# Selective-scan network on eight cores: six halves of a C product move from GpSimd to VectorE

## The chip, the cores and the metric

The kernel runs on one Trainium2 chip, on 8 of its cores. Two cores share each of the four images of the batch: both compute the two scan layers for the whole image, and from the attention stages on each of them finishes its own half of the tokens. Nothing is exchanged between cores. The metric is the device time in microseconds (us) of the slowest core.

## What is computed

The input is x of shape (4, 64, 32, 32). Two layers of a selective scan come first, then four smaller stages (a spatially varying convolution, an attention, a mixture of experts, an additive attention, a lattice mixture). The change touches only the scan of the two layers, which for each of four directions k, each of 128 channels and each of 16 states runs along the 1024 positions of the image:

```
def step(h, inp):
    ut, dt, bt, ct = inp
    dA = jnp.exp(dt[..., None] * A)
    h = dA * h + dt[..., None] * bt[:, :, None, :] * ut[..., None]
    y = jnp.sum(h * ct[:, :, None, :], axis=-1)
    return (h, y)
...
y = out_y[:, 0] + out_y[:, 2][..., ::-1] + ...   # the four directions are added up
```

Per state there are thus five pieces of work on 128 x 1024 elements: the decay exp(dt*A), the drive dt*u*B, the scan itself, the product with C, and the sum over states and directions.

## The kernel before

**Tiling.** A scan instruction works on a tile of 128 partitions by 1024 positions, which holds 64 channels of two states. A *unit* is one such tile, and a *pair* is the two units (dh = 0 and dh = 1, the lower and the upper 64 channels) of the same two states. A direction has 8 pairs, a layer 32 pairs (j = 0 to 31, four directions in a row), the two layers 64 pairs. The loops go over `TURNED`, the even j; one pass handles pair j and pair j + 1, and is called a *turn* here. There are 16 turns in a layer. Everything is written by hand, engine by engine, with semaphores between them. Nothing is planned by a scheduler.

**One turn, engine by engine.**
- VectorE (DVE) runs four scans (L1138): the even pair into `prod`, the odd pair into `state`. Then it multiplies the odd pair by C in place (L1147, `times_c`), with C spread over the partitions in the PSUM tile `P_c`. In before it does both halves of the odd pair, except in the pairs of `SHARED_PAIRS`, where it does half 0 alone.
- GpSimd (POOL) multiplies the even pair by C in place (L609), with C in one of three SBUF slots, then forms the drives of pair j + 3 (L592, into `fourth` for half 0 and `nrm` for half 1). Between these two drives it does half 1 of pair j + 1 in the pairs of `SHARED_PAIRS` (L600, `half_times_c`). Once per direction, in the turn j % 8 == 4, it first forms dt*u of the next direction (L578, `delta_u`).
- ScalarE (ACT) makes the four decays (L811: into `P_m` and `P_b` for the odd pair, into `spare` for the even pair) and, in 16 small instructions (L788), the drive of the next even pair in transposed form, in `fourth` (turned_drive).
- TensorE (PE) transposes that drive into `P_m` and `P_b` (L1578, 8 and 8 matmuls), folds the odd pair and then the even pair into the sum `P_y` (`add_up`, L1462, 8 matmuls of 512 columns each), and spreads the next C into `P_c`. The next turn's scan of the odd pair into `state` waits for the sum of the odd pair of this turn (`sums_to`).
- SyncE (SP) issues the loads of B and C rows into the three slots in the order of `row_loads()`. Load n waits until load n - 3 has been used, by GpSimd. In the same queue stand the copies that prepare the next direction: L498 (low time steps, into `lqhk`), L507 and L518 (low and high dt*u, `soft`), L512 (high time steps, `delta`). L507 comes after the load of B of the first odd pair of the new direction, L512 behind it. In layer 0 a piece of 240 KB of later weights follows each of 16 loads (L526).

**The pairs that matter.** `SHARED_PAIRS` holds in before the odd pairs 11, 19 and 27 of each layer, in the turns j = 10, 18 and 26, six in all. The turns j = 10 and j = 18 are also in ScalarE's list `late = j in (4, MS + 2, 2 * MS + 2)`, where all of the 16 scalings come after a decay (4 between the two decays of the odd pair, 12 after them); in other turns 6 of them come before the first one. PE waits ahead of the sum of a shared pair for GpSimd's half (L1669, the semaphore `shared_half`), and the slot that held its C is free only after that.

Of the kernel before, what the change touches and what calls it, by code (L numbers as in the profile page):

```python
# [31 lines left out]
MS = NS // 2  # L32
# [18 lines left out]
BLOCKS = (1, 3, 2, 0)  # L51
FOLDED = HALF + 256
TURNED = tuple(range(0, PAIRS, 2))
SHARED_PAIRS = tuple(j + 1 for j in TURNED if j >= MS and j % MS == 2)


def row_loads():

    yield "B", 1
    for j in TURNED:  # L60
        yield "C", j
        if j + 3 < PAIRS:
            yield "B", j + 3
        if j + 1 in SHARED_PAIRS:
            yield "C", j + 1
# [6 lines left out]
def nth_unit(n):  # L72

    pair, dh = divmod(n, 2)
    t, j = divmod(pair, PAIRS)
    return t * PAIRS + j // 2 * 2 + dh + 1
# [65 lines left out]
def program(nc, x, entry_w, layer_w, shared_w, pick_w, select_w, out):  # L142

    ctx = ExitStack()
    with ctx:
# [6 lines left out]
        def flag(name, per=1):  # L152
            return Flag(ctx.enter_context(nc.semaphore(name)), per)
# [195 lines left out]
        pool_multiplied = flag("pool_multiplied", PAIRS // 2)  # L349
        shared_half = flag("shared_half", len(SHARED_PAIRS))  # L350

# [19 lines left out]
        def used(load):  # L371
# [4 lines left out]
            if kind == "B":  # L376
                return drive_out.sem, nth_unit(2 * pair + 1)
            if j in SHARED_PAIRS:
                return shared_half.sem, nth_shared(t, j)
            return pool_multiplied.sem, nth_pair(pair)  # L380

        def nth_shared(t, j):

            return shared_half.at(t, SHARED_PAIRS.index(j) + 1)

# [165 lines left out]
        def _(pool):  # L551
            nc.gpsimd.memset(zeros[:], 0.0).then_inc(cleared.sem, 1)
            nc.gpsimd.memset(padded[:], 0.0).then_inc(cleared.sem, 1)
            for t in range(LAYERS):
# [26 lines left out]
                def drive(j, dh):  # L581

                    pair, kk = t * PAIRS + j, j // MS
                    load = load_of(t, "B", j)
                    n = 2 * pair + dh
                    if dh == 0:
                        pool.wait_ge(*landed(load))
                    if j % MS == 1:
                        pool.wait_ge(*spread(t, kk, dh, of_du=True))
                    if pair >= 2:  # L590
                        pool.wait_ge(scanned.sem, n - 3)
                    nc.gpsimd.tensor_tensor(drives_of[dh], (du_high if dh else du_low)[:, kk % 2, :],  # L592
                                            slots[load % 3], ALU.mult).then_inc(drive_out.sem, 1)

                def half_times_c(j):

                    pair, load = t * PAIRS + j, load_of(t, "C", j)
                    pool.wait_ge(*landed(load))
                    pool.wait_ge(scanned.sem, 2 * pair + 2)
                    nc.gpsimd.tensor_tensor(place(pair, 1), place(pair, 1), slots[load % 3],  # L600
                                            ALU.mult).then_inc(shared_half.sem, 1)
# [39 lines left out]
                for j in TURNED:  # L641
# [4 lines left out]
                    if j + 3 < PAIRS:  # L646
                        drive(j + 3, 0)
                        if j + 1 in SHARED_PAIRS:
                            half_times_c(j + 1)
# [385 lines left out]
        def _(dve):  # L1035
            for t in range(LAYERS):
# [105 lines left out]
                def times_c(pair, dh, part=slice(None)):  # L1142

                    dve.wait_ge(scanned.sem, 2 * pair + dh + 1)
                    dve.wait_ge(c_mm.sem, nth_pair(pair))
                    to = place(pair, dh)[:, part]
                    return nc.vector.tensor_tensor(to, to, P_c[:, part], ALU.mult)  # L1147

                first, end = t * PAIRS, (t + 1) * PAIRS
                for j in TURNED:  # L1150
# [7 lines left out]
                    for dh in range(2):  # L1158
                        scan(back, first + j + 1, dh)
                    shares = j + 1 in SHARED_PAIRS  # L1160
                    times_c(first + j + 1, 0).then_inc(multiplied.sem, 2 if shares else 1)
# [960 lines left out]
```

## Time and profile before

| what | us |
|---|---|
| median of 3 runs | 668.57 (667.1 to 668.61) |
| the profiled execution | 670.5 |
| span of its slowest core (core 1), first to last instruction | 668.5 |
| spans of the other seven cores | 660.6 to 665.2 |
| DVE busy on core 1 | 531.7 (80%) |
| PE busy | 552.2 (83%) |
| ACT busy | 489.8 (73%) |
| POOL busy | 388.2 (58%) |

The profile shows one execution, that of its slowest core in detail. Its span is 2.0 us less than the time of the same execution, and that time is 1.9 us above the median. The scan loop of layer 0 lies between about 33 and 224 us, that of layer 1 between about 257 and 441 us. A row of the timeline gives the start and the duration of an instruction, and in brackets how long its engine had been idle before it, and which instruction released it.

### The profile page before, as it was taken

The page shows a single profiled execution, that of the slowest core. Times are in us where ns is not written, and L with a number is a line of the kernel's source. Part 1 is how long each engine was busy: PE and PEld are TensorE (multiplying, and loading weights), DVE is VectorE, ACT ScalarE, POOL GpSimd, SP SyncE. Part 2 cuts the span into 40 slices and gives each one's busy share as a digit, 9 for nine tenths or more (in the row PEclk, how much of TensorE's full clock was granted, in tenths as well). Part 3 has the DMA queues.
Part 4 walks back from the last instruction along what each step waited for, and adds up shares of the span by engine and source line. Part 5 has one row for each costly group of instructions (what it writes and reads, how often), then busy time and mean ns, then how long its engine had stood idle before and what let it go on. Part 6 is the DMA issues. An engine that isn't in the chain of part 4 may idle for free.

```text
span 668.5 us, 7628 instructions; the slowest of 8 cores (660.6 to 668.5 us)
## 1 busy us (share of the span) xinstructions
PE 552.2 (83%) x2621; PEld 285.8 (43%) x2621; DVE 531.7 (80%) x562; ACT 489.8 (73%) x873; POOL 388.2 (58%) x192
## 2 busy tenths in 40 slices
PE   8978786857778886888778687898899998888986
PEld 3534334334333233443334343334598733333463
DVE  2789998897999667999999999975542755889755
ACT  4988978687886389978788989632366654999962
POOL 2799979789999148999898998913053000000000
PEclk9978988876898999887888889898989799989999
DMA  7057876965732004455294474200000120000000
GB/s 230 17 142 167 197 147 157 214 147 139 185 104 63 1 0 110 125 150 142 73 222 123 115 187 101 74 0 1 0 1 1 50 110 0 1 1 1 1 1 9
DMA packets 18966, 58.64 MB, mean 88 GB/s; under 512 B 3400, under 2 KB 6088, under 8 KB 18800
## 3 DMA queue, kind: packets, MB, share of 16 engines
q1 hardware_dynamic: 18928, 58.16, 35.1%
q8 instruction: 21, 0.34, 0.2%
q14 instruction: 17, 0.14, 0.1%
HBM read 47.49 MB, written 1.21 MB: 73 GB/s over the span
## 4 chain that ended last, share of the span: by engine, by line
PE 27%; ACT 23%; DVE 8%; issue 2%; POOL 2%; DVEq 0%; ACTq 0%; POOLq 0%
ACT fourth L788 8%; PE P_y L1462 5%; PE P_m L1578 3%; DVE prod L1138 3%; PE P_b L1578 2%; PE P_y L1826 2%; ACT P_m L811 2%; ACT delta L1009 2%; ACT P_b L811 2%; ACT soft L1009 2%; ACT spare L1009 2%; ACT fourth L1009 1%; PE P_b L1854 1%; PE P_y L1473 1%; PE P_m L1817 1%
## 5 line engine op out<-in xcount | busy, mean ns | idle before, releaser
L788 ACT ACTIVATE fourth<-padded,b_turned 128x128 f32<-128x128 f32 x464 | 142.9, 388 | 11.0 <-PE P_b L1578 11.0
L609 POOL TENSOR_TENSOR prod<-prod,spare 128x1024 f32<-128x1024 f32 x42 | 98.4, 2362 | 6.2 <-DVE prod L1138 6.1
L1578 PE MATMUL P_m<-shared_weights,fourth 128*128 128x128 f32 x256 | 45.0, 332 | 55.6 <-ACT fourth L788 55.6
L1462 PE MATMUL P_y<-state,shared_weights 128*64 128x512 f32 x288 | 80.4, 680 | 12.5 <-POOL state L600 5.8
L1138 DVE TENSOR_TENSOR_SCAN prod<-spare,P_m 128x1024 f32<-128x1024 f32 x32 | 73.0, 2280 | 13.0 <-ACT spare L811 9.1
L1138 DVE TENSOR_TENSOR_SCAN state<-P_m,fourth 128x1024 f32<-128x1024 f32 x32 | 72.8, 2275 | 9.3 <-PE P_y L1462 4.8
L1138 DVE TENSOR_TENSOR_SCAN prod<-spare,P_b 128x1024 f32<-128x1024 f32 x32 | 72.3, 2260 | 2.8 <-ACT spare L811 2.8
L1578 PEld LDWEIGHTS P_m<-shared_weights,fourth 128*128 128x128 f32 x256 | 36.1, 170 | 83.3 <-ACT fourth L788 75.3
L1462 PE MATMUL P_y<-prod,shared_weights 128*64 128x512 f32 x288 | 70.5, 606 | 0.0
L1138 DVE TENSOR_TENSOR_SCAN state<-P_b,nrm 128x1024 f32<-128x1024 f32 x30 | 68.1, 2269 | 1.0 <-POOL nrm L592 0.6
L1147 DVE TENSOR_TENSOR state<-state,P_c 128x1024 f32<-128x1024 f32 (+1 forms) x60 | 67.7, 1167 | 0.2 <-PE P_c L1462 0.2
L811 ACT ACTIVATE P_m<-lqhk,A_neg 128x1024 f32<-128x1024 f32 x32 | 35.6, 1111 | 25.0 <-DVE prod L1138 24.9
L609 POOL TENSOR_TENSOR prod<-prod,fourth 128x1024 f32<-128x1024 f32 x22 | 51.4, 2354 | 3.6 <-DVE prod L1138 3.6
L592 POOL TENSOR_TENSOR fourth<-soft,spare 128x1024 f32<-128x1024 f32 x20 | 47.4, 2370 | 2.2 <-issue 1.6
L592 POOL TENSOR_TENSOR nrm<-soft,spare 128x1024 f32<-128x1024 f32 x20 | 47.3, 2367 | 0.8 <-DMA soft<-soft 0.6
L1578 PE MATMUL P_b<-shared_weights,fourth 128*128 128x128 f32 x256 | 45.7, 338 | 0.8 <-DVE state L1138 0.6
L811 ACT ACTIVATE spare<-delta,A_neg 128x1024 f32<-128x1024 f32 x34 | 38.8, 1141 | 6.8 <-DMA delta<-delta 4.6
L1462 PEld LDWEIGHTS P_y<-state,shared_weights 128*64 128x64 f32 x288 | 20.1, 154 | 48.4 <-issue 38.2
L1578 PEld LDWEIGHTS P_b<-shared_weights,fourth 128*128 128x128 f32 x256 | 39.5, 177 | 2.4 <-DVE state L1138 2.3
L1462 PEld LDWEIGHTS P_y<-prod,shared_weights 128*64 128x64 f32 x288 | 21.3, 142 | 43.4 <-issue 43.1
L811 ACT ACTIVATE spare<-lqhk,A_neg 128x1024 f32<-128x1024 f32 x32 | 36.5, 1141 | 0.0
L692 ACT ACTIVATE spare<-P_m 128x256 f32<-128x256 f32 (+2 forms) x14 | 5.7, 415 | 41.4 <-PE P_m L1722 21.5
(345 smaller groups left out, 1128.5 us busy)
## 6 DMA issues: line engine op xcount, KB each, us to landing
spare<-bc_store SPq DMA_DIRECT2D x94, 256.0 KB, 4.4
fourth<-bc_store SPq DMA_DIRECT2D x46, 256.0 KB, 4.3
soft<-soft SPq DMA_DIRECT2D x18, 256.0 KB, 5.3
shared_weights<-in_shared_w SPq DMA_DIRECT2D x15, 239.5 KB, 6.5
lqhk<-delta SPq DMA_DIRECT2D x12, 256.0 KB, 6.3
delta<-gate_store SPq DMA_DIRECT2D x4, 512.0 KB, 6.3
delta<-delta SPq DMA_DIRECT2D x6, 256.0 KB, 6.2
delta<-in_pick_w SPq DMA_DIRECT2D x1, 1024.0 KB, 10.4
```

The source lines that it names most:

```text
L592: nc.gpsimd.tensor_tensor(drives_of[dh], (du_high if dh else du_low)[:, kk % 2, :], slots[load % 3], ALU.mult).then_inc(drive_out.sem, 1)
L609: last = nc.gpsimd.tensor_tensor(place(pair, dh), place(pair, dh), slots[load % 3], ALU.mult)
L788: last = nc.scalar.activation(to, du, ACT.Identity, scale=b_turned[:, kk // 2, n:n + 1])
L811: nc.scalar.activation((kept_decays if kept else spread_decays)[dh], step_high[:, kk, :] if dh else step_low[:, kk % 2, :], ACT.Exp, scale ...
L1009: nc.scalar.activation(sums[g % 4][:, :, 0:N], sums[g % 4][:, :, 0:N], ACT.Tanh).then_inc(pair_tanh.sem, 1)
L1138: nc.vector.tensor_tensor_scan(place(pair, dh)[:, back], decay[:, back], drive[:, back], 0.0, ALU.mult, ALU.add).then_inc(scanned.sem, 1)
L1147: return nc.vector.tensor_tensor(to, to, P_c[:, part], ALU.mult)
L1462: return nc.tensor.matmul(out[:, part], lhsT, rhs[:, part], start=start, stop=stop)
L1473: nc.tensor.matmul(P[:, HALF:HALF + 256], sw("center128"), SW[:, 0:256], start=True, stop=True)
L1578: last = nc.tensor.transpose((P_m, P_b)[dh][:, b * 128:b * 128 + 128], turned_drive[:, dh, b * 128:b * 128 + 128], sw("ident"))
L1817: last = nc.tensor.transpose(P_m[:, j * 128:j * 128 + 128], expd[:, n % 2, j * 128:j * 128 + 128], sw("ident"))
L1826: last = nc.tensor.matmul(P_y[:, n * 128:n * 128 + 128], g_one[:, j, :], expd_T[:, n % 2, j * 128:j * 128 + 128], start=j == 0, stop=j == ...
```

## The change

The tuple of shared pairs becomes empty. VectorE then forms both halves of the C product of all 32 odd pairs of a layer. GpSimd's six L600 instructions are gone; so are six loads of C rows (two DMAs of 256 KB each) and PE's six waits on `shared_half`.

```
-SHARED_PAIRS = tuple(j + 1 for j in TURNED if j >= MS and j % MS == 2)
+SHARED_PAIRS = ()
```

VectorE, layer 0, the end of turn j = 8 and the whole of turn j = 10, before:

```order
L1147 TENSOR_TENSOR state<-state,P_c 128x1024 x2
L1138 SCALAR_TENSOR_TENSOR prod<-spare,P_m 128x1024
L1138 SCALAR_TENSOR_TENSOR prod<-spare,P_b 128x1024
L1138 SCALAR_TENSOR_TENSOR state<-P_m,fourth 128x1024
L1138 SCALAR_TENSOR_TENSOR state<-P_b,nrm 128x1024
L1147 TENSOR_TENSOR state<-state,P_c 128x1024
```

and now:

```order
L1147 TENSOR_TENSOR state<-state,P_c 128x1024 x2
L1138 SCALAR_TENSOR_TENSOR prod<-spare,P_m 128x1024
L1138 SCALAR_TENSOR_TENSOR prod<-spare,P_b 128x1024
L1138 SCALAR_TENSOR_TENSOR state<-P_m,fourth 128x1024
L1138 SCALAR_TENSOR_TENSOR state<-P_b,nrm 128x1024
L1147 TENSOR_TENSOR state<-state,P_c 128x1024 x2
```

The turn ends with two products, as the turns without a shared pair did already.

GpSimd, layer 0, turns j = 10 and 12, before:

```order
L609 TENSOR_TENSOR prod<-prod,fourth 128x1024 x2
L592 TENSOR_TENSOR fourth<-soft,spare 128x1024
L600 TENSOR_TENSOR state<-state,spare 128x1024
L592 TENSOR_TENSOR nrm<-soft,spare 128x1024
L578 TENSOR_TENSOR soft<-delta,u_col 128x1024
L609 TENSOR_TENSOR prod<-prod,fourth 128x1024 x2
```

and now:

```order
L609 TENSOR_TENSOR prod<-prod,fourth 128x1024 x2
L592 TENSOR_TENSOR fourth<-soft,spare 128x1024
L592 TENSOR_TENSOR nrm<-soft,spare 128x1024
L578 TENSOR_TENSOR soft<-delta,u_col 128x1024
L609 TENSOR_TENSOR prod<-prod,spare 128x1024 x2
```

The second drive of pair 13, `delta_u` and the products of pair 12 each move up by one instruction; pair 12's C comes in another slot, as the slots go round by the number of the load.

SyncE, layer 0, from the load of C of pair 12 in before (in the change the same load comes one place earlier, since that of pair 11 ahead of it is gone) to the copies for the third direction, before:

```order
L488 DMA fourth<-bc_store 64x1024 x2
L526 DMA shared_weights<-in_shared_w 128x479
L488 DMA spare<-bc_store 64x1024 x2
L526 DMA shared_weights<-in_shared_w 128x479
L488 DMA spare<-bc_store 64x1024 x2
L526 DMA shared_weights<-in_shared_w 128x479
L498 DMA lqhk<-delta 64x1024 x2
L488 DMA fourth<-bc_store 64x1024 x2
L526 DMA shared_weights<-in_shared_w 128x479
L507 DMA soft<-soft 64x1024 x2
L512 DMA delta<-delta 64x1024
```

and now:

```order
L488 DMA spare<-bc_store 64x1024 x2
L526 DMA shared_weights<-in_shared_w 128x479
L488 DMA fourth<-bc_store 64x1024 x2
L526 DMA shared_weights<-in_shared_w 128x479
L488 DMA spare<-bc_store 64x1024 x2
L526 DMA shared_weights<-in_shared_w 128x479
L498 DMA lqhk<-delta 64x1024 x2
L488 DMA spare<-bc_store 64x1024 x2
L526 DMA shared_weights<-in_shared_w 128x479
L507 DMA soft<-soft 64x1024 x2
L512 DMA delta<-delta 64x1024
```

The order is the same, and each load waits for the load three places before it, which is now another one: C of pair 12 waits for the use of B of pair 11 instead of C of pair 10, B of pair 15 for C of pair 10 instead of B of pair 13, and C of pair 14 for B of pair 13 instead of C of pair 11.

## Rows read from the trace of the kernel before

**Rows 1.** Spans and granted clock of two of the cores.

```profile
core 1: 668.5 us, clock 0.918
core 5: 665.2 us, clock 0.928
```

**Rows 2.** Groups by line: xcount | busy us, mean ns | idle before, releaser.

```profile
L1147 DVE TENSOR_TENSOR state<-state,P_c 128x1024 f32<-128x1024 f32 (+1 forms) x60 | 67.7, 1167 | 0.2 <-PE P_c L1462 0.2
...
L600 POOL TENSOR_TENSOR state<-state,spare 128x1024 f32<-128x1024 f32 x6 | 14.2, 2359 | 0.0
```

**Rows 3.** Timeline, DVE: start, us, instruction; turns j = 6 and 8 begin.

```profile
71.85 2.28 DVE L1138 TENSOR_TENSOR_SCAN prod<-spare,P_m 128x1024 f32<-128x1024 f32 x1
...
82.83 2.27 DVE L1138 TENSOR_TENSOR_SCAN prod<-spare,P_m 128x1024 f32<-128x1024 f32 x1
```

**Rows 4.** Timeline, DVE, layer 0: turns j = 10, 12 and 14 begin.

```profile
94.30 2.28 DVE L1138 TENSOR_TENSOR_SCAN prod<-spare,P_m 128x1024 f32<-128x1024 f32 x1
...
105.59 2.29 DVE L1138 TENSOR_TENSOR_SCAN prod<-spare,P_m 128x1024 f32<-128x1024 f32 x1 [1.36 <-ACT spare L811]
...
110.54 2.29 DVE L1138 TENSOR_TENSOR_SCAN state<-P_m,fourth 128x1024 f32<-128x1024 f32 x1 [0.48 <-PE P_y L1462]
...
117.17 2.28 DVE L1138 TENSOR_TENSOR_SCAN prod<-spare,P_m 128x1024 f32<-128x1024 f32 x1
```

**Rows 5.** Timeline, DVE, layer 0: turns j = 18, 20 and 22 begin.

```profile
143.34 2.28 DVE L1138 TENSOR_TENSOR_SCAN prod<-spare,P_m 128x1024 f32<-128x1024 f32 x1
...
154.65 2.29 DVE L1138 TENSOR_TENSOR_SCAN prod<-spare,P_m 128x1024 f32<-128x1024 f32 x1 [1.37 <-ACT spare L811]
...
161.32 2.29 DVE L1138 TENSOR_TENSOR_SCAN state<-P_m,fourth 128x1024 f32<-128x1024 f32 x1 [2.21 <-PE P_y L1462]
...
167.96 2.28 DVE L1138 TENSOR_TENSOR_SCAN prod<-spare,P_m 128x1024 f32<-128x1024 f32 x1
```

**Rows 6.** Timeline, DVE: starts of j = 26, 28, 30, then 28, 30.

```profile
189.92 2.27 DVE L1138 TENSOR_TENSOR_SCAN prod<-spare,P_m 128x1024 f32<-128x1024 f32 x1
...
199.76 2.28 DVE L1138 TENSOR_TENSOR_SCAN prod<-spare,P_m 128x1024 f32<-128x1024 f32 x1
...
212.29 2.28 DVE L1138 TENSOR_TENSOR_SCAN prod<-spare,P_m 128x1024 f32<-128x1024 f32 x1
...
417.77 2.28 DVE L1138 TENSOR_TENSOR_SCAN prod<-spare,P_m 128x1024 f32<-128x1024 f32 x1
...
429.27 2.28 DVE L1138 TENSOR_TENSOR_SCAN prod<-spare,P_m 128x1024 f32<-128x1024 f32 x1
```

**Rows 7.** Timeline, PE: transposes, and the sums that follow shared pairs.

```profile
103.53 1.97 PE L1578 MATMUL P_m<-shared_weights,fourth 128*128 128x128 f32 x8 [3.73 <-ACT fourth L788]
...
154.34 1.92 PE L1578 MATMUL P_b<-shared_weights,fourth 128*128 128x128 f32 x8
157.50 3.68 PE L1462 MATMUL P_y<-state,shared_weights 128*64 128x512 f32 x8 [1.24 <-POOL state L600]
...
201.83 3.68 PE L1462 MATMUL P_y<-state,shared_weights 128*64 128x512 f32 x8 [1.26 <-POOL state L600]
```

**Rows 8.** Timeline, ACT: first decay of pair 21.

```profile
158.06 1.10 ACT L811 ACTIVATE P_m<-lqhk,A_neg 128x1024 f32<-128x1024 f32 x1
```

**Rows 9.** Timeline, layer 0, turn j = 16, the change of direction, DVE.

```profile
128.15 2.27 DVE L1138 TENSOR_TENSOR_SCAN prod<-spare,P_m 128x1024 f32<-128x1024 f32 x1
133.22 2.29 DVE L1138 TENSOR_TENSOR_SCAN prod<-spare,P_b 128x1024 f32<-128x1024 f32 x1 [2.79 <-ACT spare L811]
...
138.89 2.29 DVE L1138 TENSOR_TENSOR_SCAN state<-P_b,nrm 128x1024 f32<-128x1024 f32 x1 [0.62 <-POOL nrm L592]
```

**Rows 10.** Timeline, POOL: products of pair 12, second drive of pair 17.

```profile
112.94 4.66 POOL L609 TENSOR_TENSOR prod<-prod,fourth 128x1024 f32<-128x1024 f32 x2
...
136.46 2.35 POOL L592 TENSOR_TENSOR nrm<-soft,fourth 128x1024 f32<-128x1024 f32 x1 [3.79 <-DMA soft<-soft]
```

**Rows 11.** Timeline, SP: the copy L507 for the third direction is issued.

```profile
119.48 1.44 SPq L507 DMA_DIRECT2D soft<-soft  x2
```

## The prediction

> **What bounds the kernel now.** I read four views. First the cores: the time is that of core 1, which is 3.3 us longer than the next one [rows 1]. The timeline of VectorE comes next, since all of the change lies in the scan loop. There VectorE works almost without a gap, and a turn without a stall takes 10.98 us from start to start (71.85 to 82.83) [rows 3]. Four scans and two products fill that to the last tenth. So VectorE sets the pace, and the first thought is that more work on it is more time. Then I looked at every turn of before that is longer than 10.98 us, and at what released VectorE there. Last come PE, ACT, POOL and SP around those places, for who is late in its turn.
>
> A turn with a shared pair saves VectorE one product of 1167 ns, and costs GpSimd an instruction of 2359 ns [rows 2]. The question is whether the shorter turn reaches the next one's start. In two of the six it does, j = 26 of each layer: 189.92 to 199.76 is 9.84 us in layer 0 [rows 6], and that of layer 1 repeats it. In the other four it doesn't. Turn j = 10 of layer 0 takes 94.30 to 105.59, 11.29 us, with 1.36 us of idle time at its end [rows 4]; j = 18 takes 143.34 to 154.65, 11.31 us, with 1.37 us of idle [rows 5]. The two of layer 1 repeat the pattern (11.12 and 11.08 us, 1.20 and 1.15 us idle).
>
> **The added products.** Six of them, 1.14 us each by the turns (10.98 less 9.84).
> - In turns j = 10 and 18, four products: what the next scan waits for is ready only at about 11.3 us of the turn. The row names ACT's decay, but the drive is there later still: PE's transposes into `P_m` start at 103.53, when ACT's sixteenth scaling is done, and take 1.97 us, to 105.50 [rows 7]; the scan starts at 105.59 [rows 4]. This chain starts from the first scan of the turn and doesn't pass the product, so the product runs inside the idle time. Cost 0. If that cover were gone, each would cost its 1.14 us.
> - In turns j = 26, two products, with no idle time to cover them: + 2 x 1.14 = +2.3 us.
>
> **The turns after.** GpSimd's half of the shared pair ends late, PE waits for it ahead of the sum of the odd pair, and VectorE's next odd scan waits for that sum. Both halves from VectorE are there at 10.98 us of the turn, before PE has finished its transposes or within 0.5 us after.
> - j = 12, layer 0: 105.59 to 117.17 is 11.58 us. The scan at 110.54 waited 0.48 us for PE [rows 4]. With the sum early that wait goes, and nothing in the trace stands right behind it: -0.5 us.
> - j = 20, layer 0: 154.65 to 167.96 is 13.31 us, with 2.21 us of waiting up to 161.32 [rows 5]. PE waited 1.24 us for GpSimd, then its sum took 3.68 us [rows 7]. Now it can begin when the transposes end, 154.34 + 1.92 = 156.26. At worst it takes the same 3.68 us, to 159.94, and the scan comes 1.4 us earlier; with the shorter sum that most turns show, ACT's decay is last, 158.06 + 1.10 = 159.16 [rows 8], and the scan comes 2.1 us earlier. I take -2.1, since in layer 0's j = 12 PE didn't need the longer one either; -1.4 stays in the range.
> - j = 28, layer 0: 199.76 to 212.29 is 12.53 us [rows 6], again after a PE wait of 1.26 us and a sum of 3.68 us [rows 7]. Both products end at 189.92 + 10.98 = 200.90, the sum even at 3.68 us by 204.7, and the odd scan is due at 200.90 + 4.40 = 205.30. So the turn is clean: 10.98 less 12.53 = -1.55 us.
> - j = 28, layer 1: 417.77 to 429.27, the last two rows of the group, is 11.50 us [rows 6]: -0.5 us.
> - j = 12 and 20 of layer 1 are within 0.25 us of a clean turn: 0.
>
> Sum: -0.5 - 2.1 - 1.55 - 0.5 = -4.65 us, between -3.9 and -4.9.
>
> **The change of direction in layer 0.** Turn j = 16 takes 128.15 to 143.34, 15.19 us, 4.2 us over a clean one. VectorE waits 2.79 us for a decay whose input is a DMA, and later for the second drive, which GpSimd could only start at 136.46, when its DMA had landed [rows 9, 10]. Those DMAs stand in SP's queue behind loads that wait for GpSimd. Without L600 GpSimd starts the products of pair 12 at 110.6 instead of 112.94 [rows 10], as drive and `delta_u` ahead of them move up by 2.35 us. The copy L507 at 119.48 [rows 11] stands behind a load that waits for these products, so it moves up by 2.35 us. The step copy L498, ahead of it in the queue, moves up by more: C of pair 14 no longer waits behind a load that waits for L600 and the drive after it. With unchanged times to landing the second drive starts at 134.1 and ends where VectorE can scan at 136.5 instead of 138.89 [rows 9]. Of these 2.4 us, 0.5 is the earlier start already counted at j = 12: -1.9 us for this term. The step copies, earlier by more, should no longer come last. The bounds: 0, if DMA times scatter by more than this, and -4.2, if all of the excess goes because the queue is less crowded. I take -3.0, between what the shift alone gives and the floor, since 0.5 MB of transfers ahead of these copies are gone too. The other changes of direction have next to no excess, and get nothing.
>
> **What a page says against it.** The rows say that VectorE has no idle time in most turns, and that six instructions are added to it. The Trainium skill (Perfetto Trace Analysis, "Optimizing Scalar/DVE Operations") advises to offload work from a saturated VectorE to ScalarE or even GpSimd, and adds that the two share a read port, so that between them it might not help. By its first half this change is the wrong way round, and the sum would be that of the first rival below; by the rows, the offload bought time in two of six turns. For its second half the trace of before shows no cost: VectorE's product reads one input from PSUM and takes 1167 ns while GpSimd runs.
>
> **The sum.** +2.3 - 4.65 - 3.0 = -5.35 us for core 1, 670.5 to 665.1. The median lies 1.9 us under the profiled execution, so 668.57 - 5.35 = 663.2. The slowest core counts: core 5 is 3.3 us shorter [rows 1], and a core that loses less than 2 us would take over. For that I give back half a microsecond: **663.8 us**.
>
> **The rivals.**
> - *VectorE is the bound and pays everything.* The idle time at the ends of turns j = 10 and 18 would be of a kind that moves with VectorE, for instance if the chain through ACT and PE only fitted in before because of the shorter turn. Then six products cost 6 x 1.14 = +6.8 us, and with nothing returned the time is 675.4; with the sum's waits returned (-4.65), 670.7, just slower, and that is the time I give the case. It decides as soon as the transposes into `P_m` end before 10.98 us of the turn; in before they end at 11.2 [rows 4, 7]. The profile speaks for it only in the two turns j = 26. 7%.
> - *The waits go, the direction change stays.* DMA landing times scatter, and turn j = 16 keeps its 4.2 us. Then +2.3 - 4.65 = -2.35: 666.2. For it speaks that this turn has 4.2 us of excess and the same turn in layer 1 none with the same instructions, so it is DMA luck in part. 17%.
> - *The clock, not GpSimd, makes the sum late.* PE has been idle for 3 us and more before the transposes [rows 7], and that stays. If its sums stay at 3.68 us throughout, and clock losses appear in other turns, half of the waits remain: +2.3 - 2.3 and nothing or one microsecond of the direction change: 668.1. 13%.
> - *The change doesn't do what it says.* The order of both engines shows that it does; under 1%.
>
> **How the numbers follow.** The forecast with its neighbours (661 to 666) has 62%. The range 660.5 to 667.8 takes in the bounds: all of the 4.2 us and the larger returns give 661.7, and a microsecond of scatter of the slowest core lies on that; the second rival is inside, and half of the third. A measurement of this kernel can tell about 0.3%, 2 us, from no change: faster means under 666.56. The forecast's 62% and most of the second rival (666.2 is near the edge, 11 of 17) make 0.74 faster; the rest of it and the third rival 0.19 same; the first rival 0.07 slower.
>
> **What would show it.** L1147 x66 and no L600 on the page. Turns j = 10 and 18 still 11.1 to 11.3 us, with 0.2 to 0.3 us of idle in place of 1.2 to 1.4; turns j = 26 at 10.98. In turn j = 20 of layer 0 no wait over 0.9 us for PE, and PE's sum beginning right behind the transposes. L507 issued 2.3 us earlier against the turn, L498 by more, and turn j = 16 at 12 to 13.5 us. The prediction is wrong if turns j = 10 and 18 grow past 11.4 us, or if PE waits for VectorE's second product where it had waited for GpSimd. It is wrong too if turn j = 16 stays at 15 us.

## The result and the profile after

| | before | after |
|---|---|---|
| time, median of 20 runs of each, taken in turn on the same chips | 668.16 us | 665.57 us |
| ratio after/before, 95% interval | | 0.9966 [0.9957, 0.9975] |
| mean core span (mean of all eight cores; before: the 22 runs taken beside experiments 1, 2, 3 and 5) | 663.2 us | 661.3 us |
| profiled execution: time, and span of its slowest core | 670.5, 668.5 (core 1) | 666.34, 664.6 (core 3) |
| core 1 in the profiled execution | 668.5 us | 660.8 us |

The change makes the kernel faster by 0.34%, 2.6 us by the medians beside each other and 3.0 us against the median of the first three runs. The forecast was 4.8 us, to 663.8; the measured time lies inside its range, and the gain is about half of what was forecast. The mean core span, the plain average of the eight cores' spans, fell by only 1.9 us. Ratios and mean core spans, here and below, are of executions outside the chip's slower state, and where a profile shows one die (four cores) in it, the cores of the other are read.

The page of after, its head and its groups:

```profile
span 664.6 us, 7610 instructions; the slowest of 8 cores (659.7 to 664.6 us)
...
PE 559.7 (84%) x2621; PEld 285.4 (43%) x2621; DVE 537.2 (81%) x568; ACT 489.9 (74%) x873; POOL 374.5 (56%) x186
...
L1147 DVE TENSOR_TENSOR state<-state,P_c 128x1024 f32<-128x1024 f32 (+1 forms) x66 | 74.6, 1172 | 1.0 <-PE P_c L1462 1.0
```

L1147 is there 66 times instead of 60, and L600 is gone [rows 2]. VectorE is busy 6.9 us longer in L1147 (74.6 against 67.7), and the kernel is faster. One product still takes 1.17 us.

The cores of after:

```profile
core 1: 660.8 us, clock 0.938
core 2: 661.3 us, clock 0.898
core 3: 664.6 us, clock 0.898
...
core 7: 659.7 us, clock 0.937
```

Core 1 lost 7.7 us, and another core is now the last [rows 1]. So the forecast's own core gained even more than its sum, and the kernel less.

VectorE of after, core 1, timeline (start, us, instruction), the starts of turns j = 10, 12, 14 and what lies in between, then turn j = 16 and the starts of 18, 20, 22, 26, 28, 30:

```profile
93.67 2.28 DVE L1138 TENSOR_TENSOR_SCAN prod<-spare,P_m 128x1024 f32<-128x1024 f32 x1
...
102.41 2.32 DVE L1147 TENSOR_TENSOR state<-state,P_c 128x1024 f32<-128x1024 f32 x2
104.97 2.29 DVE L1138 TENSOR_TENSOR_SCAN prod<-spare,P_m 128x1024 f32<-128x1024 f32 x1 [0.24 <-ACT spare L811]
...
109.48 2.29 DVE L1138 TENSOR_TENSOR_SCAN state<-P_m,fourth 128x1024 f32<-128x1024 f32 x1
...
116.14 2.28 DVE L1138 TENSOR_TENSOR_SCAN prod<-spare,P_m 128x1024 f32<-128x1024 f32 x1
...
127.12 2.28 DVE L1138 TENSOR_TENSOR_SCAN prod<-spare,P_m 128x1024 f32<-128x1024 f32 x1
...
134.94 2.29 DVE L1138 TENSOR_TENSOR_SCAN state<-P_b,nrm 128x1024 f32<-128x1024 f32 x1 [1.18 <-issue]
...
139.39 2.28 DVE L1138 TENSOR_TENSOR_SCAN prod<-spare,P_m 128x1024 f32<-128x1024 f32 x1
...
150.38 2.27 DVE L1138 TENSOR_TENSOR_SCAN prod<-spare,P_m 128x1024 f32<-128x1024 f32 x1
...
161.35 2.27 DVE L1138 TENSOR_TENSOR_SCAN prod<-spare,P_m 128x1024 f32<-128x1024 f32 x1
...
183.31 2.27 DVE L1138 TENSOR_TENSOR_SCAN prod<-spare,P_m 128x1024 f32<-128x1024 f32 x1
194.30 2.27 DVE L1138 TENSOR_TENSOR_SCAN prod<-spare,P_m 128x1024 f32<-128x1024 f32 x1
205.28 2.27 DVE L1138 TENSOR_TENSOR_SCAN prod<-spare,P_m 128x1024 f32<-128x1024 f32 x1
```

Turn j = 10 is 11.30 us long, as before (11.29), with both products in it: the 1.36 us of idle time [rows 4] has shrunk to 0.24. Turn 12 is 11.17 us (before 11.58), turn 16 is 12.27 (15.19) [rows 9], turn 20 is 10.97 (13.31) [rows 5], turn 26 is 10.99 (9.84) and turn 28 is 10.98 (12.53) [rows 6].

That is one core. The same turn lengths, read from VectorE's timeline of every core of a profiled execution and averaged over the eight:

```
us, mean of 8 cores       j=10   12     16     18     20     26     28
layer 0 before            11.04  11.66  13.41  11.14  13.17   9.85  11.71
layer 0 after             11.11  11.04  11.40  11.06  11.10  10.98  10.98
layer 0 after, repeated   11.06  11.04  11.16  11.05  11.06  10.98  10.98
layer 1 before            10.83  11.22  11.27  11.00  11.21   9.85  11.09
layer 1 after             11.15  11.16  11.07  11.14  11.15  10.98  10.98

us, mean of 8 cores   ahead   scan of layer 0   between   scan of layer 1   behind it
before                33.01   176.01            44.55     171.11            239.12
after                 32.85   172.25            44.73     171.76            240.30
after, repeated       32.74   171.84            44.57     171.18            240.41
```

("After, repeated" is the run `again` below. A scan is counted from the start of turn 0 to the start of turn 30.) The second block splits the core span: -0.2 us ahead, -3.8 in layer 0, +0.2 between, +0.6 in layer 1, +1.2 behind the scan, together -1.9 us, as much as the timed runs gave. GpSimd and SyncE of core 1 show how layer 0 got it, first the products of pair 12 and the second drive of pair 17:

```profile
109.89 4.69 POOL L609 TENSOR_TENSOR prod<-prod,spare 128x1024 f32<-128x1024 f32 x2
...
132.51 2.35 POOL L592 TENSOR_TENSOR nrm<-soft,spare 128x1024 f32<-128x1024 f32 x1 [4.30 <-DMA soft<-soft]
```

SyncE's queue, with the copy L498 of before first:

```profile
114.17 1.19 SPq L498 DMA_DIRECT2D lqhk<-delta  x2
```

and now:

```profile
109.41 1.10 SPq L498 DMA_DIRECT2D lqhk<-delta  x2
...
116.47 1.10 SPq L507 DMA_DIRECT2D soft<-soft  x2
```

Against the start of turn j = 10 (94.30 before, 93.67 now) the copy L507 goes out at 22.80 instead of 25.18 us, 2.4 earlier (2.35 was forecast). L498 goes out at 15.74 instead of 19.87, 4.1 earlier ("by more" was forecast). The drive starts at 38.84 instead of 42.16, 3.3 earlier [rows 10, 11]. It still waits for its DMA, now 4.30 us.

### The profile page after: what moved, and what is told of

It reads as the page before. It is cut to its first block, busy times and chain, and to the rows that moved or that the text cites. A ratio compares the mean times of both kernels' runs of the same rounds, so it can differ in the third digit from the quotient of the medians.

```text
span 664.6 us, 7610 instructions; the slowest of 8 cores (659.7 to 664.6 us)
## 1 busy us (share of the span) xinstructions
PE 559.7 (84%) x2621; PEld 285.4 (43%) x2621; DVE 537.2 (81%) x568; ACT 489.9 (74%) x873; POOL 374.5 (56%) x186
## 4 chain that ended last, share of the span: by engine, by line
PE 28%; ACT 24%; DVE 8%; issue 2%; POOL 1%; DVEq 0%; ACTq 0%
ACT fourth L788 8%; PE P_y L1462 4%; PE P_b L1578 3%; DVE prod L1138 3%; PE P_m L1578 3%; PE P_y L1826 2%; ACT P_b L811 2%; ACT P_m L811 2%; ACT delta L1009 2%; ACT soft L1009 2%; ACT spare L1009 2%; ACT fourth L1009 2%; PE P_b L1854 1%; PE P_m L1817 1%; PE P_c L1854 1%
## 5 line engine op out<-in xcount | busy, mean ns | idle before, releaser
L609 POOL TENSOR_TENSOR prod<-prod,spare 128x1024 f32<-128x1024 f32 x44 | 103.1, 2362 | 15.2 <-DVE prod L1138 15.2
L1462 PE MATMUL P_y<-state,shared_weights 128*64 128x512 f32 x288 | 82.1, 694 | 7.7 <-DVE state L1147 6.7
L1578 PE MATMUL P_m<-shared_weights,fourth 128*128 128x128 f32 x256 | 43.0, 322 | 49.3 <-ACT fourth L788 49.2
L1147 DVE TENSOR_TENSOR state<-state,P_c 128x1024 f32<-128x1024 f32 (+1 forms) x66 | 74.6, 1172 | 1.0 <-PE P_c L1462 1.0
L1462 PE MATMUL P_y<-prod,shared_weights 128*64 128x512 f32 x288 | 75.1, 642 | 0.0
L1578 PEld LDWEIGHTS P_m<-shared_weights,fourth 128*128 128x128 f32 x256 | 33.9, 162 | 79.1 <-ACT fourth L788 73.0
L592 POOL TENSOR_TENSOR nrm<-soft,spare 128x1024 f32<-128x1024 f32 x21 | 49.6, 2362 | 5.5 <-DMA soft<-soft 5.5
L592 POOL TENSOR_TENSOR fourth<-soft,spare 128x1024 f32<-128x1024 f32 x21 | 49.7, 2368 | 2.6 <-issue 1.6
L609 POOL TENSOR_TENSOR prod<-prod,fourth 128x1024 f32<-128x1024 f32 x20 | 46.8, 2357 | 4.4 <-DVE prod L1138 4.4
```

The source lines that it names most:

```text
L609: last = nc.gpsimd.tensor_tensor(place(pair, dh), place(pair, dh), slots[load % 3], ALU.mult)
L1462: return nc.tensor.matmul(out[:, part], lhsT, rhs[:, part], start=start, stop=stop)
L1578: last = nc.tensor.transpose((P_m, P_b)[dh][:, b * 128:b * 128 + 128], turned_drive[:, dh, b * 128:b * 128 + 128], sw("ident"))
```

## The experiments

Each time below is a ratio to the kernel before on the same chip, with its 95% interval.

**1. Is the product free in turns j = 10 and 18?** From the changed kernel:

```
-times_c(first + j + 1, 0).then_inc(multiplied.sem, 2 if shares else 1)
-if j + 2 < PAIRS and not shares:
+times_c(first + j + 1, 0).then_inc(multiplied.sem, 2 if j in (10, 18) else 1)
+if j in (10, 18):
+    dve.wait_ge(scanned.sem, 2 * (first + j + 1) + 2)
+elif j + 2 < PAIRS and not shares:
```

> The changed kernel, with half 1 of the product with C left out in pairs 11 and 19 of both layers (nobody forms it, so part of the output is not computed). Theory (the product is hidden): turns j = 10 and 18 wait at their ends for the transposed drive, which does not depend on the product, so they stay as in the changed kernel, 11.0 to 11.3 us, and the ratio to the kernel before stays at 0.9966. Rival (VectorE pays every product): each of the four turns gets 1.1 us shorter, 4.5 us in all, ratio 0.990.

Measured: 0.9963 [0.9945, 0.9982], beside the change's 0.9966. VectorE, core 1, timeline, and the transposes that it waited for (their line numbers are shifted by 2):

```profile
103.82 1.19 DVE L1147 TENSOR_TENSOR state<-state,P_c 128x1024 f32<-128x1024 f32 x1
106.49 2.29 DVE L1138 TENSOR_TENSOR_SCAN prod<-spare,P_m 128x1024 f32<-128x1024 f32 x1 [1.48 <-ACT spare L811]
...
104.32 1.97 PE L1580 MATMUL P_m<-shared_weights,fourth 128*128 128x128 f32 x8 [3.73 <-ACT fourth L788]
```

With the product left out (nobody forms it, so part of the output is missing) 1.48 us of idle time are back, and the turn is 11.41 us long. The means of cores 0 to 3 are 11.18 and 11.12 us for j = 10 and 18 of layer 0, no shorter than with the product. The first rival (VectorE pays everything, 4.5 us here) is out.

But the product isn't free on every core. Core 3 of the same execution, transposes and next scan; its turn began at 93.73:

```profile
102.97 1.09 PE L1580 MATMUL P_m<-shared_weights,fourth 128*128 128x128 f32 x8 [3.62 <-ACT fourth L788]
...
104.27 2.29 DVE L1138 TENSOR_TENSOR_SCAN prod<-spare,P_m 128x1024 f32<-128x1024 f32 x1 [0.60 <-PE P_m L1580]
```

This turn is 10.54 us long. The transposes start 9.2 us into these turns on every core of before, of after and of this run, and take between 1.09 us (the full clock) and 1.97 us (the lower one). With 1.97 us they end at 11.2 us, and the product is hidden; with 1.09 us they end at 10.3 us, and the product is what holds the turn at 10.98. Before had 11 of these 32 turns (four per core) under 10.95 us, down to 10.42; after has none. In after, VectorE could have started 0.09 us behind the end of the transposes; what is missing from there to 10.98 us, averaged over the cores and added up over the four turns, is 0.6 us. That is an estimate of what the four products cost per core, where the forecast had 0. The mean core span, 660.1 us here against 661.3 of the change, leaves room for that, but 5 runs of another set don't measure it.

**2. The exchange between VectorE and PE alone.** From the kernel before: VectorE forms the product, PE doesn't wait, and GpSimd does an equal instruction on other data in the same place, so that its queue and the loads stay as they were.

```
-nc.gpsimd.tensor_tensor(place(pair, 1), place(pair, 1), slots[load % 3],
+nc.gpsimd.tensor_tensor(x_parts[:].rearrange("p a b -> p (a b)"), zgate[:], slots[load % 3],
...
-shares = j + 1 in SHARED_PAIRS
+shares = False
...
-if j + 1 in SHARED_PAIRS:
-    pe.wait_ge(shared_half.sem, nth_shared(t, j + 1))
```

> The kernel before in everything but the product: VectorE forms both halves, GpSimd keeps an instruction of the same size at the same place (from the gate and the loaded slot into a tile that nobody reads yet), SP keeps its six loads, PE no longer waits for GpSimd's half. Theory: the sums of turns j = 20 (2.1 us), 12 (0.6) and 28 (0.8) come back, the two products of j = 26 cost 2.3, and turn j = 16 of layer 0 stays long, 13.4 us as a mean over the cores: net -1.2 us, ratio 0.998. Rival (the whole gain lies in the product's move): turn j = 16 shortens too, ratio 0.9966.

Measured: 1.0022 [0.9996, 1.0049]. Turn j = 20 of layer 0 does fall, 13.17 to 11.21 us, and j = 28 to 10.98, but j = 26 costs 1.13 us in each layer and turn 16 stays at 13.21. The turns came out as expected, and the mean core span of the profiled execution is 1.2 us lower (662.5 against 663.8), but the expected ratio of 0.998 lies outside the interval: in the timed runs the mean core span is 663.9 against 663.2. Taking the product from GpSimd's hands into VectorE's buys nothing measurable by itself: the waits that go pay for the products. What the change gains must come from the two things held fast here, GpSimd's time and the loads.

**3, 4. Which of the two, GpSimd's time or the loads?** From the changed kernel, a filler at L600's places, and no loads:

```
+if j in (10, 18, 26):
+    nc.gpsimd.tensor_tensor(x_parts[:].rearrange("p a b -> p (a b)"), zgate[:], zgate[:], ALU.mult)
```

> The changed kernel (no loads for the shared pairs), with an instruction of 2.36 us that nobody waits for put on GpSimd at the places of its six old halves. Theory (GpSimd's time moves the copies): L507 is issued 2.3 us later against the turn than in the changed kernel, turn j = 16 of layer 0 is long again, 13 us as a mean over the cores against 11.4, ratio 0.998 to 0.999. Rival (the loads that are gone from the queue do it): turn j = 16 stays at 11.4 us and the ratio at 0.9966.

The filler was meant to take 2.36 us as L600 did, but it reads one tile instead of two different ones, and took 1.89 (POOL, core 1):

```profile
104.39 1.89 POOL L651 TENSOR_TENSOR x_parts<-zgate 128x1024 fp32r<-128x1024 f32 x1
```

And the loads kept, GpSimd giving the slot free with an instruction of one column (0.1 us). The lines are against the kernel before; as in experiment 2, VectorE forms both halves and PE doesn't wait:

```
-nc.gpsimd.tensor_tensor(place(pair, 1), place(pair, 1), slots[load % 3],
-                        ALU.mult).then_inc(shared_half.sem, 1)
+nc.gpsimd.memset(x_parts[:, 0, 0:1].bitcast(F32), 0.0).then_inc(shared_half.sem, 1)
```

> The changed kernel with the six loads of C rows kept in SP's queue and in the slots, and GpSimd releasing each slot with an instruction of one column in place of its 2.36 us. Together with the two kernels before it this closes a square: loads and GpSimd's time kept (turn j = 16 of layer 0 measured 13.2 us as a mean over the cores), time alone kept (12.5), neither (the changed kernel, 11.4). Theory (both count, about half each): turn j = 16 at 12.2 us, ratio 0.998. Rival A (the loads alone count): 12.9 us or more, ratio 1.000. Rival B (GpSimd's time alone counts): 11.4 us, ratio 0.9966.

The four corners, all with VectorE forming both halves; the last is the changed kernel, in both of its sets of runs:

```
GpSimd's time  loads   kernel         ratio                     turn 16, layer 0, mean   mean core span
2.36 us        kept    only_product   1.0022 [0.9996, 1.0049]   13.21                    663.9
1.89 us        gone    pool_busy      0.9991 [0.9960, 1.0022]   12.46                    662.3
0.1 us         kept    loads_kept     0.9974 [0.9950, 0.9998]   11.91                    662.1
gone           gone    after          0.9966 [0.9957, 0.9975]   11.40                    661.3
gone           gone    again          0.9953 [0.9936, 0.9971]   11.16                    661.5
```

The row that shows it is the second scan of the odd pair in turn 16, VectorE, core 1, with both kept (its line numbers are shifted by 3):

```profile
134.02 2.29 DVE L1141 TENSOR_TENSOR_SCAN state<-P_b,nrm 128x1024 f32<-128x1024 f32 x1 [0.91 <-POOL nrm L592]
```

With the loads kept, the same scan (line numbers shifted by 1):

```profile
134.91 2.29 DVE L1139 TENSOR_TENSOR_SCAN state<-P_b,nrm 128x1024 f32<-128x1024 f32 x1 [0.67 <-POOL nrm L592]
```

By turn 16 both halves are together worth 1.8 to 2.05 us of these means. GpSimd's time accounts for 1.3 of it with the loads kept (13.21 to 11.91). The loads account for 0.5 to 0.75 with the time gone (11.91 to 11.40 or 11.16). The step from 13.21 to 12.46 is not the loads alone, as the filler was shorter by 0.5 us. Each mean is of one execution, and single cores scatter: between 10.98 and 15.44 us in before, 10.99 and 14.36 in `pool_busy`, 10.98 and 12.65 in `loads_kept`. So the share of the loads is weakly measured, and the sum of both well: the seven other profiled kernels that have neither ahead of this turn are at 11.0 to 11.5 us, and the three that have both (before, `only_product`, `share11_19`) at 12.65 to 13.4. The intervals of the ratios overlap between neighbours, but the ends are apart, 1.0022 from 0.9966 and from 0.9953. The second rival (turn 16 is luck of the DMAs and stays) is out: at the mean of eight cores the turn follows the two causes.

**5, 6. Pair by pair.** From the changed kernel, only pair 27 shared:

```
-SHARED_PAIRS = ()
+SHARED_PAIRS = (27,)
```

> The changed kernel, but pair 27 of each layer shared as before. Theory: turn j = 26 is 9.85 us again in both layers (-2.3 us), turn j = 28 goes back to 11.7 us in layer 0 and 11.1 in layer 1 as means over the cores (+0.8): net -1.4 us against the changed kernel, ratio to the kernel before 0.9945. Rival (the slowest core always is one whose turn j = 28 takes 12.5 us): net -0.7 us or nothing, ratio 0.9955 to 0.9966.

And only pairs 11 and 19:

```
-SHARED_PAIRS = ()
+SHARED_PAIRS = (11, 19)
```

> The changed kernel, but pairs 11 and 19 of each layer shared as before, pair 27 not. Theory (in turns j = 10 and 18 VectorE's product was hidden, so sharing them only costs): turns j = 10 and 18 keep 11.0 to 11.3 us, turn j = 20 of layer 0 is 13.2 us again, j = 12 11.6, j = 16 13.4: 4 to 5 us more than the changed kernel, ratio 1.003. Rival (each shared half saves VectorE its 1.1 us, as one would count from busy time): 4.5 us less, ratio 0.990.

Measured: 0.9955 [0.9940, 0.9970] with pair 27 shared, 1.0021 [0.9994, 1.0048] with 11 and 19. All of the gain is in pairs 11 and 19. Pair 27 was shared at a small profit by the mean core span, 659.7 us with it against 661.3 and 661.5 without; the time of the slowest core doesn't show it (0.9955 against 0.9966 and 0.9953), as the expectation's rival said. Its turn is 9.85 us and the next one 11.56 in layer 0 and 11.20 in layer 1: 1.13 us won twice, 0.58 and 0.22 given back. VectorE with pairs 11 and 19 shared, core 3, in turn 20:

```profile
152.90 2.29 DVE L1138 TENSOR_TENSOR_SCAN prod<-spare,P_m 128x1024 f32<-128x1024 f32 x1 [1.37 <-ACT spare L811]
...
159.57 2.29 DVE L1138 TENSOR_TENSOR_SCAN state<-P_m,fourth 128x1024 f32<-128x1024 f32 x1 [2.21 <-PE P_y L1462]
```

Both of before's waits are back as they stood in [rows 5], to the hundredth: 1.37 that the short turn can't use, and 2.21 that GpSimd's late half makes. Over the cores it is less than before had: turn 20 is at 12.44 us on average (expected 13.2, before 13.17) and turn 16 at 12.65 (expected 13.4).

**7. What holds turns j = 10 and 18.** The reason given was ScalarE's sixteenth scaling and the transposes behind it. In these turns and in j = 4 the code puts all scalings behind ScalarE's first decay; from the changed kernel:

```
-late = j in (4, MS + 2, 2 * MS + 2)
+late = j == 4
```

> The changed kernel with j = 10 and j = 18 taken off ScalarE's list of late scalings, so that 6 of the 16 scalings come before the first decay there as in other turns. Theory (the ends of turns j = 10 and 18 wait for the chain scalings, then transposes): both turns go from 11.1 us as a mean to 10.98, 0.5 us in all for the two layers, ratio 0.996. Rival (something else ends these turns): no shorter turns, ratio 0.9966 or above.

Measured: 0.9922 [0.9890, 0.9954]. Turns 10, 12, 18 and 20 are 10.98 us in both layers. PE, core 1, timeline, first the changed kernel:

```profile
102.91 1.97 PE L1578 MATMUL P_m<-shared_weights,fourth 128*128 128x128 f32 x8 [3.73 <-ACT fourth L788]
```

and with the scalings early:

```profile
101.31 1.09 PE L1578 MATMUL P_m<-shared_weights,fourth 128*128 128x128 f32 x8 [1.46 <-ACT fourth L788]
```

The transposes start 7.5 us into the turn (it begins at 93.83) instead of 9.2, and VectorE starts the next one at 104.81, 10.98 later, without idle time. So the chain that held these turns was this one. It also shows that VectorE is the bound as soon as the chain is short: here the product does fill the turn. The size of the gain isn't explained by it. The four turns of both layers give back 1.1 us together, but turn 14 of layer 0 and turns 14 and 22 of layer 1 got 0.2 to 0.3 us longer (11.36, 11.31 and 11.30 us), and the two scans together are as long as in the changed kernel (344.1 against 344.0 us). The 2.1 us of mean core span (659.3 against 661.3) show up in the profile ahead of the scan (0.4) and behind it (1.4), and why was not isolated.

**8, 9. The clock.** Four more matmuls of the kind that `hold_pace` issues (of zeros, added to the sum; the profile records each as two), in most turns:

```
+if j not in SKIP_PAIRS and j + 2 != 2 * MS:
+    for _ in range(4):
+        hold_pace()
```

> The changed kernel with four more matmuls of zeros (as hold_pace's) in TensorE's idle time ahead of the transposes of most turns, 0.5 us each at most. The question is the third rival of the prediction, that TensorE's clock sets the time of the sums and transposes. If the clock matters: the granted clock in the scan loop rises from 0.88 to above 0.95, turns of 11.3 us become 10.98, 2 us or more in all, ratio 0.993. If the idle stretches are not what holds VectorE: the granted clock rises and the ratio stays at 0.9966. If the matmuls themselves come in the way: turns over 11.3 us, ratio above 0.999.

Measured: 1.0122 [1.0081, 1.0162]. The mean granted clock in the scan rose from 0.88 to 0.96, and the turns 14 to 28 are at 10.98 to 11.03 us, but each such matmul takes 0.9 us of PE. Turn j = 2 grew to 16.2 and 16.9 us, and PE comes late to the final sums. PE, core 4, timeline, at the end of layer 0 (ten records are five such matmuls, the four and the one that was there):

```profile
212.69 0.73 PE L1462 MATMUL P_c<-parts,pick_bc 64*128 64x512 f32 x2
213.35 4.51 PE L1615 MATMUL P_y<-shared_weights,zeros 128*64 128x512 f32 x10
217.78 1.12 PE L1462 MATMUL P_b<-xs,shared_weights 64*128 64x512 f32 x2
```

Then two of them in the turns 12 and 16 to 24 alone, where PE had room:

```
+if 12 <= j <= 24 and j + 2 != 2 * MS:
+    for _ in range(2):
+        hold_pace()
```

> The changed kernel with two more matmul pairs of zeros (0.9 us each) ahead of the transposes in turns j = 12 to 24 alone, since four in every turn stood in the way at the beginning and at the end of a layer. Theory (the clock sets how late the transposes are, and so the 0.3 us beyond 10.98 of some turns): mean of turns 12 to 28 falls from 11.1 to 11.0 us in both layers, 1 to 1.5 us in all, ratio 0.9945. Rival (the clock does not matter for VectorE's turns): ratio 0.9966 or above.

Measured: 0.9949 [0.9935, 0.9962], and the changed kernel repeated in the same set 0.9953 [0.9936, 0.9971]. Windows of core 1, two stretches of two turns each (window, us, busy time of PE, PEld, DVE, ACT and POOL with counts, PEclk, DMA share, GB/s), the changed kernel repeated:

```profile
150.00:172.00 22.00, 19.74 (x79) 9.65 (x76) 21.72 (x13) 18.56 (x42) 19.31 (x10) 0.74 0.74 169
370.00:392.00 22.00, 17.83 (x85) 9.47 (x84) 22.00 (x13) 19.48 (x44) 19.03 (x10) 0.92 0.71 167
```

and with the two matmuls:

```profile
150.00:172.00 22.00, 19.31 (x92) 8.52 (x90) 22.00 (x13) 19.30 (x44) 21.53 (x10) 1.00 0.67 171
370.00:392.00 22.00, 20.56 (x95) 9.23 (x94) 22.00 (x13) 19.28 (x42) 19.34 (x10) 1.00 0.62 154
```

The clock was granted in full (2.4 GHz) in both stretches. The turns there lose their last tenth or two, and the mean core span is 660.0 us against 661.5. The time is better by only 0.4 us (665.2 against 665.6), inside the intervals. So the clock costs the changed kernel something, 1.5 us a core by what these few matmuls gave back; they leave out the early turns and didn't lift every core (cores 4 and 5 stayed at 0.82 in the scan of layer 0), so it can be more.

The repeat of the changed kernel, with nothing altered:

> The changed kernel once more, on the same chip as the three that follow, to compare them with it. Both theories: ratio 0.9966 to the kernel before, turn j = 16 of layer 0 at 11.4 us as a mean over the cores. If the gain rests on how DMAs happen to land on one chip, the ratio comes out near 1.000 and turn j = 16 near 13 us.

Measured: 0.9953 [0.9936, 0.9971], turn 16 at 11.16 us. The gain came back, and so did the short turn 16.

**10, 11. Combinations.** Pair 27 shared and the scalings early:

```
-SHARED_PAIRS = ()
+SHARED_PAIRS = (27,)
...
-late = j in (4, MS + 2, 2 * MS + 2)
+late = j == 4
```

> The changed kernel with pair 27 shared again and with turns j = 10 and 18 off ScalarE's late list. Theory (the two act in different turns, so they add up): ratio 0.990, from 0.9955 and 0.9922 and their 0.9966 in common, with 0.0005 to spare. Rival (the slowest core takes back one of them): no better than the late list alone, 0.9922.

The same with the matmuls of `warm_mid` added:

> The former kernel with the two matmul pairs of zeros in turns j = 12 to 24. Theory (the clock counts beside the other two): 0.5 to 1 us under the former. Rival (turns are already held at 10.98 us by VectorE, or the matmuls come in the way of the transposes that are now earlier): the same or slower than the former.

Measured: 0.9928 [0.9909, 0.9948] and 0.9890 [0.9874, 0.9906]. The two edits together take the mean core span to 658.1 us, 3.4 below the repeated one, of 1.9 and 2.2 that each took alone. The time doesn't follow: 663.5 us, as with the scalings early alone (663.4), and the expected 0.990 lies outside the interval. Layer 0's turn 28 is 11.68 us and turn 22 is 11.51 there. With the clock held, turn 28 is 11.14, the mean core span 657.0, and the time **661.06 us** (660.3 to 661.5), the fastest version here, 1.1% below before and 0.7% below the changed kernel. The matmuls took 2.5 us off the time, more than the 0.5 to 1 expected. By these means sharing pair 27 costs less in the next turn while PE's clock is high (11.14 us with the matmuls, 11.68 without), though only one execution of each says so.

## Why the prediction missed by half

The direction was right and the time lies in the range, but the gain was about half of the forecast. The waits and the copies moved as worked out; the sum stood on one core, the product in turns j = 10 and 18 wasn't free on every core, and a part that no term held got longer. Terms of the sum, in us (each against before; two values are the two turns or layers):

```
term                              forecast   core 1        mean of 8 cores
products, j=10 and 18, layer 0    0          0.0, -0.3     +0.1, -0.1
products, j=10 and 18, layer 1    0          -0.15, -0.1   +0.3, +0.1
products, j=26, both layers       +2.3       +2.3          +2.3
j=12, layer 0                     -0.5       -0.4          -0.6
j=16, layer 0                     -3.0       -2.9          -2.0
j=20, layer 0                     -2.1       -2.3          -2.1
j=28, layer 0                     -1.55      -1.55         -0.7
j=28, layer 1                     -0.5       -0.5          -0.1
behind the scan                   0                        +1.2
```

- **Products.** Right for core 1 and where the transposes ran at the lower clock: 0 in turns 10 and 18 of layer 0, and +1.13 in each turn 26. A small miss: the cover needs transposes of 1.97 us, as in [rows 7]. Turns 10 and 18 of before were 10.4 to 10.8 us long on some cores, where the transposes took 1.09 to 1.5 us (turn 10 of layer 1 was 10.83 on average), and the longer 11.12 of core 1 had been read as the pattern. So some of the short turns had been used, and the products cost an estimated 0.6 us per core, where the sum had 0.
- **PE's wait.** The wait for GpSimd went, 5.8 us in all, but the prediction's sign of being wrong "if PE waits for VectorE's second product where it had waited for GpSimd" came partly true. The group of PE's odd sums, slowest core, after:

```profile
L1462 PE MATMUL P_y<-state,shared_weights 128*64 128x512 f32 x288 | 82.1, 694 | 7.7 <-DVE state L1147 6.7 <-ACT ysum L869 1.0
```

  and before:

```profile
L1462 PE MATMUL P_y<-state,shared_weights 128*64 128x512 f32 x288 | 80.4, 680 | 12.5 <-POOL state L600 5.8 <-DVE state L1147 5.6 <-ACT ysum L869 1.1
```

  VectorE's share grew from 5.6 to 6.7 us and GpSimd's 5.8 are gone. Of VectorE's own waits for this sum, 2.1 us of 4.8 are left on these cores. Turn 20 came out at the full 2.1 us.
- **Turn 16.** The direction was right, and the copies moved as worked out (2.4 us). 3.0 was right for core 1 (2.9). The mean was 2.0, because most other cores had less to lose: 13.4 us on average against core 1's 15.2. The shift alone would have been 1.9; the further 1.1 us taken for the emptier queue is what the mean doesn't show.
- **Turn 28.** It is clean, as forecast. But only four cores had the 12.3 to 12.5 us in layer 0; the others were at 10.98 before. The mean gain is half of core 1's.
- **The step that failed: "Sum: ... for core 1 ... a core that loses less than 2 us would take over. For that I give back half a microsecond."** Core 1 was the slowest of one execution, in part because it held both long turns, 16 and 28, and which core is the slowest changes from one execution to the next. The other cores had at least 3.3 us less to begin with [rows 1]. Summing the same terms with the means of eight cores gives +2.3 - 0.6 - 2.0 - 2.1 - 0.7 - 0.1 = -3.2; with core 1's they gave -5.35. A give-back of about 2 us was due, not 0.5. (The small slip in 663.22 + 0.5 = 663.7, given as 663.8, changes nothing.)
- **What no term held: +1.2 us behind the scan**, in a part that the change doesn't touch (240.30 and 240.41 against 239.12), about half of it in the group norm and half in attention. It isn't there with pair 27 shared (239.25) or the scalings early (238.91), is with the filler (240.45), and is half there in `only_product`, `loads_kept`, `warm_mid` and `share11_19` (239.75 to 239.84). Within one execution the cores differ more than that, from 238.6 to 241.1 us in after, and before was profiled once, so part of it can be scatter. PE and VectorE at the end of layer 1 on the slowest core of after show part of how it can come about. PE, core 3:

```profile
412.89 1.94 PE L1462 MATMUL P_y<-state,shared_weights 128*64 128x512 f32 x8 [1.15 <-DVE state L1147]
...
421.63 1.97 PE L1578 MATMUL P_b<-shared_weights,fourth 128*128 128x128 f32 x8 [0.30 <-DVE state L1138]
...
423.87 3.68 PE L1462 MATMUL P_y<-state,shared_weights 128*64 128x512 f32 x8 [0.27 <-DVE state L1147]
```

  and its windows (columns as above):

```profile
412.00:420.00 8.00, 5.32 (x20) 1.54 (x20) 8.00 (x5) 6.58 (x18) 6.37 (x4) 1.00 0.26 73
421.00:430.00 9.00, 8.43 (x29) 3.52 (x27) 9.00 (x6) 3.53 (x4) 7.36 (x4) 0.62 0.00 0
```

  The clock fell from 1.00 to 0.62 behind a stretch in which PE was busy for 5.3 of 8 us, its sum took 3.68 us instead of 1.94, and VectorE's last sum waited 3.93 us for PE, where core 1 of before waited 1.63:

```profile
439.22 1.28 DVE L1169 TENSOR_TENSOR ysum<-ysum,P_y 128x512 f32<-128x512 f32 x2 [3.93 <-PE P_y L1462]
```

  But this place holds little of the 1.2 us: at the end of these sums the mean over the cores is 0.0 to 0.2 us later than before. Why it is 1.2 us longer behind the scan was not isolated, and stays open.
- **The rivals.** The first fell to `left_out`, though a part of it is true where the clock is high. The second, turn 16 left to luck, fell to the four corners and to the repeat (11.16). The third had a true half: the clock is worth about 1.5 us a core or more, but its forecast time of 668.1 is too long by 2.5.
- **The rule on offloading** (the Trainium skill, Perfetto Trace Analysis, "Optimizing Scalar/DVE Operations") says that taking work off a saturated VectorE, even to GpSimd, may make sense. The measurement decides by place: at pair 27 the advice held by 1.7 to 1.9 us of mean core span (the times, 0.9955 with it and 0.9966 and 0.9953 without, don't tell), at pairs 11 and 19 the opposite did (1.0021).

## What to carry to other kernels

Work taken off the busiest engine is only worth what reaches its next start: look at the idle time at the end of the shortened turn, and ask which chain ends there (here, ScalarE's scalings and PE's transposes) and at which clock it was seen: the same chain left room for the product with transposes of 1.97 us and not with 1.09. An engine that gives buffers free charges its time again where loads stand in a queue behind it, here at a change of direction some 30 us later. And where the time is that of the slowest of eight cores, make the sum on every core's timeline: of a term that only the slowest core has, the kernel gets no more than that core's lead over the next one.

## What the runs showed of the hardware that was not expected

- PE's clock has a part in what GpSimd's offload is worth. At the full clock eight transposes took 1.09 us and a sum of eight matmuls 1.94 us, at the lower level (1.2 GHz) 1.97 and 3.68 us, so turns 10 and 18 of before, with one product, ran from 10.42 to 11.33 us. With two more matmuls of zeros, 0.9 us each, in some turns the stretch from 150 to 172 us of core 1 went from 0.74 to 1.00 granted, with PE's busy time nearly unchanged (19.7 and 19.3 us).
- Four of the same matmuls in most turns cost 1.2%: five in a row take 4.51 us of PE ahead of the final sums.
- The exchange of one instruction of 2.36 us on GpSimd against one of 1.17 on VectorE was even within the interval (1.0022 [0.9996, 1.0049]), though VectorE is the engine without gaps. An equal product with one tile read twice took GpSimd 1.89 us instead of 2.36.
